# Attention scores in 32x64 TensorE tiles, turns of two steps, one step in eight copied by ScalarE

### What does this kernel compute?

```python
q, k, v = (qkv[0], qkv[1], qkv[2])                     # [4, 16, 1024, 64] each
scores = jnp.einsum('bhid,bhjd->bhij', q, k) * scale
rel = jnp.arange(t)[None, :] - jnp.arange(t)[:, None] + (t - 1)
bias = rel_bias[rel]                                   # table of 255 rows: most of bias is its last row
scores = scores + bias.transpose(2, 0, 1)[None]
attn = jax.nn.softmax(scores, axis=-1)
out = jnp.einsum('bhij,bhjd->bhid', attn, v)
out = out.transpose(0, 2, 1, 3).reshape(b, t, h * dh)
return out @ w_out.T
```

### What was edited?

Each score matmul with 64 dims is split into two that accumulate, each with 32 rows (dims) and 64 columns (queries). The even step of a double uses row groups 0 and 1, the odd step groups 2 and 3, so the eight tiles of the array hold both steps. Queries and keys lie in four groups of partitions, which are filled by 32 DMAs per unit, where there were 8. VectorE turns two steps in one instruction. In steps 3 and 11 of a unit, where the bias is one constant over a row, ScalarE copies the scores from PSUM to SBUF and VectorE reduces them there, with no bias added. The pieces use whole PSUM banks of `o_ps` between the value runs, and the value runs are two shares of 14 and 18 blocks where there were three of 5, 13 and 14.

```diff
-PV_STEPS = {2: (1, 0, 5), 4: (1, 5, 18), 6: (1, 18, 32), 10: (0, 0, 5), 12: (0, 5, 18), 14: (0, 18, 32)}
+COPIED = (3,)
+PV_STEPS = {4: (1, 0, 7), 6: (1, 7, 16), 12: (0, 0, 7), 14: (0, 7, 16)}
+PIECES = ((0, "v", 0, 0, 0), (0, "v", 1, 1, 0), (2, "y", 0, 2, -1), (2, "y", 1, 3, -1), (2, "q", 0, 0, 1),
+          (8, "q", 1, 0, 1), (8, "k", 0, 1, 1), (10, "y", 2, 2, -1), (10, "y", 3, 3, -1), (10, "k", 1, 0, 1))
...
                 def place_qk(n, a):
-                    rows = slice(DH * a, DH * a + DH)
                     sync.wait_ge(qk_staged, 4 * n + 4)
                     sync.sem_inc(sync_passed, 1)
                     if not (isinstance(n, int) and n == 0):
-                        sync.wait_ge(scored, STEPS * n - (QT if a == 0 else 0))
-                    for half in range(2):
-                        sync.dma_start(q_set[a][DH * half:DH * half + DH, :],
-                                       stage[rows, 0, :]).then_inc(qk_placed[a], 16)
-                    for half in range(2):
-                        sync.dma_start(k_set[a][DH * half:DH * half + DH, :],
-                                       stage[rows, 1, half * HALF:(half + 1) * HALF]).then_inc(qk_placed[a], 16)
+                        for slot in range(SLOTS):
+                            sync.wait_ge(scored[slot], 4 * (QT * n - (SLOTS * 2 if a == 0 else 0)))
+                    for quad in range(QUADS):
+                        for dims in range(2):
+                            rows = slice(DH * a + QUAD * dims, DH * a + QUAD * dims + QUAD)
+                            own = slice(QUAD * quad, QUAD * quad + QUAD)
+                            tiles = stage[rows, 0, :].rearrange("p (i r k) -> p r i k", r=2, k=P)[:, quad // 2]
+                            sync.dma_start(q_set[a][own, dims, :].rearrange("p (i k) -> p i k", k=P),
+                                           tiles).then_inc(qk_placed[a], 16)
+                            half = quad % 2
+                            sync.dma_start(k_set[a][own, dims, :],
+                                           stage[rows, 1, half * HALF:(half + 1) * HALF]).then_inc(qk_placed[a], 16)
...
+                    if s < STEPS and copied_by_act(u, s + 1):
+                        g = STEPS * u + s + 1
+                        r = (s + 1) % SCORE_RING
+                        act.wait_ge(scored[(s + 1) % SLOTS], 4 * (QT * u + s // 2) + 4)
+                        if live(u, s + 1 - SCORE_RING):
+                            act.wait_ge(turned, g - SCORE_RING + 1)
+                        nc.scalar.activation(scores[:, r, :], s_ps[:, (s + 1) % SLOTS, :], ACT.Copy).then_inc(copied, 1)
...
+                def smallest(u, s):
+                    if copied_by_act(u, s):
+                        r = s % SCORE_RING
+                        dve.wait_ge(copied, copies(u, s))
+                        nc.vector.tensor_reduce(low[:, r:r + 1], scores[:, r, :], axis=AX.X, op=ALU.max,
+                                                negate=True).then_inc(largest, 1)
+                        return
...
+                def turn(u, i):
+                    if not live(u, i) or i >= STEPS:
+                        return
+                    dve.wait_ge(exped, STEPS * u + i + 2)
...
+                    nc.vector.transpose(p_turned[:, run, i % QT:i % QT + 2, :].rearrange("p s k -> p (s k)"),
+                                        scores[:, i % SCORE_RING:i % SCORE_RING + 2, :].rearrange("p s k -> p (s k)")
+                                        ).then_inc(turned, 2)
...
-                def score(u, t):
-                    g = STEPS * u + t
-                    a, qt = t // QT, t % QT
-                    if t % QT == 0:
-                        pe.wait_ge(qk_placed[a], 64 * u + 64)
-                    if live(u, t - 2):
-                        pe.wait_ge(biased, g - 1)
-                    for h in range(2):
-                        rows = slice(DH * h, DH * h + DH)
-                        last = nc.tensor.matmul(s_ps[:, t % 2, h * HALF:(h + 1) * HALF],
-                                                q_set[a][rows, qt * P:(qt + 1) * P], k_set[a][rows, :],
-                                                start=True, stop=True)
-                    last.then_inc(scored, 1)
...
+                def score(u, s):
+                    a = s // QT
+                    if s % QT == 0:
+                        pe.wait_ge(qk_placed[a], 256 * u + 256)
+                    for dims in range(2):
+                        for t in (s, s + 1):
+                            if dims == 0 and live(u, t - SLOTS):
+                                before = t - SLOTS if t >= SLOTS else t - SLOTS + STEPS
+                                unit = u if t >= SLOTS else u - 1
+                                if copied_by_act(unit, before):
+                                    pe.wait_ge(copied, copies(unit, before))
+                                else:
+                                    pe.wait_ge(biased, summed(unit, before))
+                            for half in range(2):
+                                quad = 2 * (t % 2) + half
+                                rows = slice(QUAD * quad, QUAD * quad + QUAD)
+                                for side in range(2):
+                                    at = t % QT // 2 * P + DH * side
+                                    last = nc.tensor.matmul(
+                                        s_ps[DH * side:DH * side + DH, t % SLOTS, half * HALF:(half + 1) * HALF],
+                                        q_set[a][rows, dims, at:at + DH], k_set[a][rows, dims, :],
+                                        start=(dims == 0), stop=(dims == 1))
+                                    if dims == 1:
+                                        last.then_inc(scored[t % SLOTS], 1)
```

More of the change, by code:

```diff
@@ L48 @@
 SCORE_RING = 4
-EXP_LAG = 1
+SLOTS = 2
 T_LAG = 2
@@ L90, with pieces_at @@
 W_COLS = 2 * IC * D + I
[L93 to L102, removed]
+def pieces_at(u, s):
+    listed = [(t, what, i, bank, u + offset) for t, what, i, bank, offset in PIECES
+              if not isinstance(u, int) or 0 <= u + offset < UNITS]
     if isinstance(u, int) and u == UNITS - 1:
-        listed += [(STEPS + t, what, i, 0) for t, what, i, offset in PIECES if what == "y"]
-    return listed
+        listed += [(t, what, i, bank, u) for t, what, i, bank in LAST_PIECES]
+    return [(what, i, bank, n, pieces_before(u) + place + 1)
+            for place, (t, what, i, bank, n) in enumerate(listed) if t == s]
 def pieces_before(u):
@@ L111, in pieces_before, with written @@
         return len(FIRST_PIECES)
[L112 to L138, removed]
+    none_yet = sum(1 for p in PIECES if p[4] < 0)
+    return len(FIRST_PIECES) - none_yet + len(PIECES) * u
+def written(u, what, i):
+    return pieces_before(u) + 1 + [p[1:3] for p in PIECES if p[4] >= 0 or u > 0].index((what, i))
 def units(engine, slot, drain):
@@ L159, in live, with output_at @@
     return index >= 0 or not (isinstance(u, int) and u == 0)
+def output_at(u, s):
+    if s in (0, QT) and not live(u, s - STEPS // 2 - 1):
+        return None
+    return {0: 2 * u - 2, QT: 2 * u - 1, STEPS: 2 * u, LAST_PV + 2: 2 * u + 1}.get(s)
 def run_at(u, s, steps):
+    if s == LAST_PV and steps is PV_STEPS:
+        return 1, 2 * u + 1
     t = s % STEPS
-    if t not in steps:
+    if t not in steps or s > LAST_PV:
         return None
@@ L170, in run_at, with copied_by_act, copies, summed @@
         return None
-    if s >= STEPS and run == 0:
+    if s >= STEPS and run == 0 or s >= LAST_PV and steps is PV_STEPS:
         return None
     return run, 2 * (u if run == 0 or s >= STEPS else u - 1) + run
+def copied_by_act(u, s):
+    return s % QT in COPIED
+def copies(u, s):
+    return 2 * len(COPIED) * u + sum(1 for t in range(s + 1) if copied_by_act(u, t))
+def summed(u, s):
+    return (STEPS - 2 * len(COPIED)) * u + sum(1 for t in range(s + 1) if not copied_by_act(u, t))
 def ln2_batch(u, s, when):
@@ L492, in attention @@
         v_stage = sbuf("v_stage", [P, 2, QT, DH])
-        q_set = [sbuf(f"q_set{a}", [P, T]) for a in range(2)]
-        k_set = [sbuf(f"k_set{a}", [P, HALF]) for a in range(2)]
+        q_set = [sbuf(f"q_set{a}", [P, 2, HALF]) for a in range(2)]
+        k_set = [sbuf(f"k_set{a}", [P, 2, HALF]) for a in range(2)]
         v_set = [sbuf(f"v_set{a}", [P, QUADS, QT, DH]) for a in range(2)]
-        s_ps = ctx.enter_context(nc.psum_tensor("s_ps", [P, 2, T], F32))
+        s_ps = ctx.enter_context(nc.psum_tensor("s_ps", [P, SLOTS, T], F32))
         o_ps = ctx.enter_context(nc.psum_tensor("o_ps", [P, QUADS, 512], F32))
-        regions = [o_ps[:, 2 * r:2 * r + 2, RUN_COLS:2 * RUN_COLS] for r in range(2)]
         w_qk_loaded = sem("w_qk_loaded")
@@ L514, in attention @@
         v_placed = [sem(f"v_placed{a}") for a in range(2)]
-        scored = sem("scored")
+        scored = [sem(f"scored{slot}") for slot in range(SLOTS)]
         biased = sem("biased")
+        copied = sem("copied")
```

(193 more changed lines are left out.)

74 lines of the change are left out of this document (32 added, 42 removed).

### What does the profiler show before the change?

How to read it: one execution, slowest core, us unless ns; L and a number is a source line. 1 busy time by engine, 2 the same in 40 slices (tenths; PEclk the granted TensorE clock), 3 DMA queues, 4 the chain that set the end, 5 groups by cost and what they waited for, 6 DMA issues and landing times. The chain is left out here.

```text
span 1559.9 us, 52409 instructions
## 1 busy us (share of the span) xinstructions
PE 1455.5 (93%) x20997; PEld 897.5 (58%) x20997; DVE 1392.4 (89%) x1971; ACT 933.4 (60%) x1555; POOL 516.7 (33%) x490
## 2 busy tenths in 40 slices
PE   6799999999999999999999999999999999874677
PEld 3356656566666565665665656666656565552565
DVE  7599999999999999999999999999999999997996
ACT  4466666666666666666666666666666666652342
POOL 4312232223222322123222322232223322456865
PEclk8799999999999999999999999999999999997897
DMA  6444444444444443444444444444444444410000
GB/s 191 110 102 102 109 118 105 100 106 111 104 108 103 104 104 92 94 109 107 101 104 113 116 101 100 106 114 108 100 98 106 100 96 93 99 29 1 7 20 28
DMA packets 90237, 148.95 MB, mean 95 GB/s; under 512 B 22208, under 2 KB 35712, under 8 KB 90192
## 3 DMA queue, kind: packets, MB, share of 16 engines
q1 hardware_dynamic: 88208, 143.43, 39.0%
q0 software_dynamic: 1840, 4.52, 0.9%
q10 hardware_dynamic: 144, 0.39, 0.1%
HBM read 9.85 MB, written 4.19 MB: 9 GB/s over the span
## 5 line engine op out<-in xcount | busy, mean ns | idle before, releaser
L696 ACT ACTIVATE scores<-scores,low 128x1024 f32<-128x1024 f32 x512 | 587.5, 1148 | 301.0 <-DVE low L729 301.0
L729 DVE CUSTOM_DVE_ANT_0 scores<-s_ps,strip 128x1024 f32<-128x1024 f32 x512 | 619.1, 1209 | 131.3 <-PE s_ps L841 118.0
L739 DVE STREAM_TRANSPOSE p_turned<-scores 128x1024 f32<-128x1024 f32 x512 | 634.9, 1240 | 0.0
L841 PE MATMUL s_ps<-k_set,q_set 64*128 64x512 f32 x2048 | 534.3, 629 | 14.2 <-DVE low L729 7.4
L859 PE MATMUL o_ps<-p_turned,v_set 32*64 32x256 f32 x16384 | 517.6, 380 | 11.5 <-ACT y_out L681 11.5
L859 PEld LDWEIGHTS o_ps<-p_turned,v_set 32*64 32x64 f32 x16384 | 372.0, 132 | 214.1 <-issue 110.8
L604 POOL TENSOR_TENSOR y_out<-y_out,row_inv 128x512 f32<-128x512 f32 x128 | 133.1, 1040 | 725.9 <-ACT y_out L681 725.9
L841 PEld LDWEIGHTS s_ps<-k_set,q_set 64*128 64x128 f32 x2048 | 172.6, 188 | 216.2 <-issue 130.9
L607 POOL TENSOR_TENSOR x_sb<-x_sb,y_out 128x512 f32<-128x512 f32 x128 | 164.5, 1285 | 10.1
L819 PEld LDWEIGHTS o_ps<-wout_gated,o_t 128*128 128x128 f32 x1024 | 119.1, 191 | 50.2 <-issue 47.2
L826 PE MATMUL o_ps<-hT,w_pair 128*128 (+1 forms) x512 | 130.0, 397 | 7.6 <-issue 6.0
(11 more groups left out here) (115 smaller groups left out, 715.5 us busy)
## 6 DMA issues: line engine op xcount, KB each, us to landing
v_set<-v_stage SPq DMA_DIRECT2D x1024, 64.0 KB, 2.0
q_set<-stage SPq DMA_DIRECT2D x128, 256.0 KB, 3.7
h_unit<-hT SPq DMA_DIRECT2D x32, 512.0 KB, 3.3
k_set<-stage SPq DMA_DIRECT2D x128, 128.0 KB, 3.7
x_sb<-x_in SPq DMA_DIRECT2D x4, 512.0 KB, 6.9
corner_up<-bias_t SPq DMA_DIRECT2D x1, 2048.0 KB, 10.1
corners<-corner SPq DMA_DIRECT2D x1, 2048.0 KB, 7.5
strip<-corners POOLq DMA_DIRECT2D x16, 128.0 KB, 2.9
```

The lines of the kernel that those rows point to most:

```text
L696: nc.scalar.activation(scores[:, r, :], scores[:, r, :], ACT.Exp, scale=-1.0, bias=low[:, r:r + 1], accum_out=row_sum[:, i:i + 1]).then_in ...
L729: nc.vector.tensor_tensor_reduce(out=scores[:, r, :], in0=s_ps[:, s % 2, :], in1=strip[a][:, first:first + T], scale=-1.0, scalar=BIG, op0 ...
L739: nc.vector.transpose(p_turned[:, run, i % QT, :], scores[:, i % SCORE_RING, :]).then_inc(turned, 1)
L841: last = nc.tensor.matmul(s_ps[:, t % 2, h * HALF:(h + 1) * HALF], q_set[a][rows, qt * P:(qt + 1) * P], k_set[a][rows, :], start=True, sto ...
```

### How fast was the old version?

| what | value |
|---|---|
| median of three runs | 1562.32 us |
| profiled execution, its own time | 1561.68 us |
| its span in the profile | 1559.9 us |
| TensorE matmuls busy | 1455.5 us (93%) |
| VectorE busy | 1392.4 us (89%) |
| ScalarE busy | 933.4 us (60%) |
| GpSimd busy | 516.7 us (33%) |
| score matmuls, L841 | 534.3 us, 2048 records |
| value matmuls, L859 | 517.6 us, 16384 records |
| turns, L739 | 634.9 us, 512 |
| bias and smallest, L729 | 619.1 us, 512 |
| DMAs | 148.95 MB, SyncE's queue 39.0% of 16 engines' span |

### What was predicted before the run?

SyncE was taken to become the limit: 43.0 against 42.07 us over 31 units is +29, first placing +7.6, shorter last unit about -4, so 1562.3 + 33 = 1595; predicted 1600 us, range 1535 to 1665.

### Faster or slower?

The kernel now needs 10.2% more time.

The changed kernel takes 1721.88 us (median of four runs, 1719.76 to 1723.26) against 1562.47 us before: a ratio of 1.102, with an interval of 1.1005 to 1.1043. It is 159 us slower.

The account below looks back on a forecast made before the run.

Parts of the forecast that it names:

- the placing by SyncE: On SyncE's one queue: query and key starts grow from 8 to 32 per unit, 15.1 us more, making SyncE the limit.
- that a unit would therefore last 43.0 us: Per unit: SyncE's work of 28.8 us plus 15.1, less about 1, sets the length, 43.0 against 42.07 before.
- a chain from the staging of the last key piece: Between units: last key piece staged some 30 us in, then 16 starts (10 us) and a landing (2 us).
- the halved clock: TensorE after idling near 3 us before each unit: 2 us more per unit, 60 us in all; chance a fifth.
- the first placing: The first placing of queries and keys: adds 7.6 us to the kernel.
- 42.07 us for a unit before: One unit (two heads of one batch) of the kernel before: 42.07 us, with TensorE busy 41.86 of it.
- TensorE's saving: Scores and values sharing one tiling: 0.25 us saved per switch, about a dozen per unit, so TensorE needs near 39.5 us.
- the copy by ScalarE: ScalarE's copy is off the path: the four value and projection doubles keep TensorE longer than the slots do.
- The strongest way to faster: A small-tile start costs only 0.5 us, SyncE fits in 39.5 us: about 1490 us; faster in all had 0.22.

### Why was the prediction right in direction and wrong in size?

The forecast was 1600 us (1535 to 1665) with slower at 0.70; the kernel took 1721.88.

**What costs the time.** Queries and keys are placed by 32 DMA starts per unit in place of 8, one after another on SyncE, each 0.64 to 0.67 us, at 64 KB as at 128 KB. They hold TensorE idle for 120.9 us in all, and behind that idle time its clock is often halved. With the starts halved at the same bytes the changed kernel fell from 1721.88 to 1580.69 us, that is by 141.2. And the kernel before, given 32 starts and nothing else of the change, took 1779.38 us in place of 1561.15. A second, smaller cost is an order on ScalarE: the eviction that the value run waits for came behind the second exponential. Putting it ahead brought another 47.9 us, down to 1532.79. What is left of the change is then faster than the kernel before by 28.4 us, or 1.8% (1561.15 in the same series). Both runs place some rows of queries and keys wrongly, with the same amount of work; they show what the starts and the order cost, and are not kernels to use. Each step was made on top of the one before, so the worth of the second holds only with the starts halved.

**Right: the placing by SyncE holds TensorE up.** The forecast counted 24 more starts at 0.63 us and came to 43 us of work for SyncE in a unit. Counted in the trace of the changed kernel it is 43.5: 20.1 for 32 value starts (0.63 each), 0.54 for the copy of h, 21.0 for 32 query and key starts (0.67 and 0.64), and 1.9 between the groups.

**Wrong: that a unit would therefore last 43.0 us.** This is the step that failed. It took all 13.3 us per unit that SyncE had waited before as time to fill. But 3.3 us a unit stayed (43.0 us in 13 units): 2.8 for the value run, behind which the second head's values may be placed, and 0.55 for the staging of the last key piece. Both hang on TensorE's progress in the unit, and TensorE waited 3.28 us for SyncE at the unit's start: each waited for the other.

The forecast had checked its 43.0 by a chain from the staging of the last key piece, "some 30 us in", over 16 starts (10 us) and a landing (2 us). That chain is the one that closes last, and its first term was too small. The piece was staged 33.1 us in (709.33 to 742.47), where the kernel before had it 26.8 us in, because the change computes it one double later (step 10 in place of 8) and ScalarE evicts it behind the second exponential (with half the starts and the evictions ahead it was staged 30.9 us in). Then come 0.25 us to the first start, 10.5 us for 16 starts, and 1.5 us until the last has landed: 45.4, as measured (709.33 to 754.72). SyncE's own way to that point is almost as long: 21 us up to the end of the value run, 10 us for 16 value starts, 1.5 us to the end of the copy of h, 32.5 in all. In 27 units in a row, from 152.21 to 1403.38 us, the staging ended last, 0.6 us behind the copy. With the 32 starts in place no run moved either alone; an estimate from these rows is that an earlier staging alone would gain 0.6 us a unit at most, and fewer value starts alone nothing. In the kernel before with 32 starts it was the other way round: there SyncE came 5.4 us behind the staging.

**Wrong in weight: the halved clock.** The forecast gave it a fifth, at 2 us in every unit, 60 us in all. It came in 23 of 31 units and cost 1.85 us in one of the clearest (47.2 against 45.4 us); with the starts halved TensorE's busy time was 31.1 us less, about half of the 60. The mean unit was 46.67 us. Against 41.58 before, 31 units make 158 us, and the first placing holds TensorE 6.2 us longer (12.92 against 6.69; the forecast said 7.6): a little more than the loss of 159 us.

**Wrong: 42.07 us for a unit before.** That was the length of a stretch picked by eye; starts that recur once a unit are 41.58 us apart. It hid 0.5 us per unit, 15 us in all.

**Half right: TensorE's saving.** The forecast reckoned with about 0.25 us for each switch of tiling and with a unit of near 39.5 us if SyncE kept up. The switch is real. Before, a value share began 1.92 us after the two scores ahead of it had begun; with scores in the values' tiles it begins 1.72 us after them (724.68 to 726.40), the 1.71 worked out from columns alone. And where a 128x128 projection follows these same scores in the changed kernel, it begins 1.90 us after them (483.31 to 485.21). The Trainium skill, "TensorEngine Tiling (Array Packing)", section "Key Properties", says that changing the mode of tiling drains the engine. The trace agrees in that such a change costs these 0.20 us; the draining itself it does not show. But with the starts halved the saving did not show, for it had turned into the wait of 0.92 us per head for the third eviction. With that gone too a unit took 40.5 us (seven units between 412.26 and 695.91 us), not 39.5: in the double with three pieces behind them the scores still take 2.57 us from their start to the next work, because their second PSUM slot is free only when VectorE has ended the step before.

**Right, but only by the trace: the copy by ScalarE.** It takes 1.03 us, and none of TensorE's listed waits is for it. But VectorE's maximum in SBUF takes 1.22 us, as long as the 1.22 us of the instruction with bias that it stands for. VectorE gains nothing per step. No run took the copy away, so what it is worth in all stays open.

**The strongest way to faster,** that a start of a small tile costs 0.5 us, was wrong: it costs 0.64 to 0.67. What made the kernel faster in the runs was fewer starts, and then the order on ScalarE; whether a right placing can do with 16 starts a unit, no run shows.

### What carries over to other kernels?

When a change multiplies small DMAs on one queue, count starts and not bytes, and follow the queue's fixed order around until it closes: a wait of the queue is slack only if what it waits for does not itself depend on what the queue starts next. Take each term of that chain from where the new order puts it: here the last piece came one double later than before. The Trainium skill, "DMA: Bandwidth & Descriptors", section "Rules for kernel authors", advises joining many small transfers into one large; halving the starts here, at the same bytes, gave 141.2 us. And where a busy engine saves time, look for the in-order engine that must now deliver earlier: one eviction behind one exponential held 47.9 us back.

### What did the runs show of the hardware that was not expected?

- SyncE's start took 0.59 us for 32 KB, 0.59 to 0.63 for 64 KB and 0.62 for 128 KB. In the kernel before the median was 0.55 for 256 KB, but 1.14 (0.53 to 1.30) for the 128 KB key starts, each behind starts of 256 KB that had not landed; why these took longer no run shows.
- A change of tiling between scores and values (64x128 to 32x64) cost 0.20 us: 1.92 us from one to the other, against 1.72 where both are in 32x64.
- After one and the same idle time of 3.3 us TensorE's clock was at 1.00 in one unit and at 0.50 in another; with waits of 2.3 us, in the kernel before with 32 starts, the scores behind them took 1.99 us in one unit and 2.69 in the one before it.
